# Constants filled in the set-up, weights turned behind the router, and queries and keys sent part by part in 1 KB pieces

## The chip, the cores and the metric

One core of one Trainium2 chip. The metric is the device time of one execution in microseconds, the median of the runs shown. In profile rows PE is TensorE's matmul, PEld its weight load, DVE VectorE, ACT ScalarE, POOL GpSimd and SP SyncE; a name with a q behind it is the engine's instruction queue, where it issues DMAs.

## The reference

`x` is 16 rows of 512 tokens with 128 numbers each, float32. Four layers are added to it in turn, each on a layer-normalised x:

1. a router layer: per row the 128 tokens with the highest router score are replaced by their mirror token (`output.at[topk_index].set(x[l - 1 - topk_index])`); the attention in front of it is overwritten in full, so only scores, choice and mirror count;
2. a mixture of 8 experts with one expert to a token: layernorm with the expert's own gain and offset, 128 to 512, relu, 512 to 128, residual;
3. attention with 16 heads of 8 numbers over 512 tokens: q, k, v from `w_qkv`, a rotation of q and k by cosine and sine, softmax, `w_out`;
4. the same mixture of experts again.

## The kernel before

The program is a series of blocks; within a block every engine has its own list of instructions, written out by hand or with a loop, and the lists meet only by semaphores. A block ends when all engines are through. `hold` (lines 54 to 57) is a wait with a count behind it.

**Set-up** (`setup`, lines 195 to 405). SP loads x in four quarters into `tiles`, then the expert weights. POOL makes constants (lines 270 to 291), then waits for the router and multiplies x by it (line 300). PE turns small inputs and mirrors rows; DVE takes statistics of each quarter (line 365), norms, sums the scores (line 358) and picks 128 per row with `max` and `match_replace` (lines 397 to 399).

**Route** (`route`, lines 448 to 680). Tokens go in 8 chunks of 8 tiles. DVE first copies `taken` (line 593), then for each chunk adds the mirrored tokens (line 599), takes statistics (line 605) and norms; ACT normalises (line 550), PE turns and multiplies with the centroids, DVE gives each token a row of its expert's region (`place`), and POOL scatters each tile to `sorted_rows` by an indirect DMA (line 677), 64 of them. POOL's list begins with row numbers, with `fill_pads` (line 438: 16 x 256 zeros per partition) and with two copies that widen the table of angles (line 668). Before their chunks, PE and ACT turn `w_qkv`, `w_out` and the widened table into `wt`, `wp` and `turn_t` (lines 532 to 540 and 573 to 584). SP stores dump rows (line 504), and SP and ACT store pads behind each region (`send_pads`, line 446) once the counts are known.

**Experts** (`experts`, lines 698 to 858, run twice). 72 blocks of 128 tokens: SP loads a block (line 741, six blocks ahead), DVE copies the expert's `w1` (line 752), PE turns, multiplies up (line 797) and down (line 806), ACT applies relu (line 837), DVE adds and POOL sends the rows to their places (line 846). In the first run POOL also clears the memory of attention (`clear`, lines 682 to 696): `val` three times, and `q_t` and `k_t` three times each, one behind each of its first sends.

**Attention** (`attention`, lines 860 to 1456), 16 rows b. PE projects a row into q and k, plain and turned (two each), and v, five projections through one bank `p_b`, which ACT empties after each (`projected`, lines 1235 to 1249). `rotate_and_split` (lines 959 to 971) multiplies by cosine and sine, adds, and splits the float32 sum into three bfloat16 parts. POOL does it for q and k of every row, but DVE does k of row 0. `spread` (lines 976 to 989) stores the three parts of q (k = 0) or of k (k = 1) to HBM in one DMA, waits for the landing, and reads them back in 12 DMAs of 64 KB, each to 8 partitions, so that the parts stand below each other in `q_t` or `k_t`. SP does this for row b + 2 while row b is computed, ACT for k of row 0. SP's list for a row is: `maxima(b, 1)`, a load of xr, a load of xb, `spread` of q, `spread` of k, `maxima(b + 1, 0)` (lines 1006 to 1019). `maxima` sends six small copies of the negated maxima into `q_t` (line 1003). On PE a row is 16 steps of four tiles: a tile of maxima for row b + 1 (line 1344), which DVE reduces (line 1123), scores of row b (line 1316), which ACT takes to exponentials, and values (line 1330). The first maxima of a row wait for all of its spreads (line 1340), the first scores for the six copies (line 1313):

```python
                            if n == 0:
                                for k in range(2):
                                    pe.wait_ge(rows_in[k], 192 * (b + 1))
...
                            if s % 8 == 0 and k == 0:
                                pe.wait_ge(neg_in[s // 8], 96 * b + 96)
```

Of the kernel before, what the change touches and what calls it, by code (L numbers as in the profile page):

```python
# [149 lines left out]
def build(nc, x, router_w, router_b, w_qkv, w_out, cent, ln_g, ln_b, w1, b1, w2, b2, rope, out):  # L150
# [18 lines left out]
    with ctx:  # L169
# [22 lines left out]
        val_set, rows_set = sem("val_set"), sem("rows_set")  # L192


        def setup():


            with ExitStack() as own:
# [32 lines left out]
                with nc.Block(no_gpsimd_drain=True) as block:  # L231
# [36 lines left out]
                    def _(pool):  # L268
# [22 lines left out]
                        pool.sem_inc(const_ready, 1)  # L291

# [143 lines left out]
        def fill_pads(pool, pads, ready):  # L436

            pool.memset(pads[:, :, 0:2 * D], 0.0).then_inc(ready, 1)
            pool.iota(pads[:, :, 2 * D].bitcast(I32), [[P, pads.shape[1]]], base=T, channel_multiplier=1).then_inc(ready, 1)

# [7 lines left out]
        def route(rows, tiles, taken):  # L448
# [10 lines left out]
            with ExitStack() as own:  # L459
# [13 lines left out]
                pads = sb("pads", [P, E + DUMP, ROW], to=own)  # L473
# [22 lines left out]
                with nc.Block(no_gpsimd_drain=True) as block:  # L496

                    @block.sync
                    def _(sp):

                        sp.wait_ge(pad_ready, 3)
# [8 lines left out]
                    def _(pe):  # L510
# [20 lines left out]

                        pe.wait_ge(w_in, 48)
# [8 lines left out]
                        chunk(0)  # L541
                        with pe.Fori(1, CHUNKS) as r:
                            chunk(r)

                    @block.scalar
                    def _(act):
# [25 lines left out]
                        act.dma_start(wraw[:, 3, :], w_out).then_inc(w_in, 16)  # L572
                        act.wait_ge(w_done, 1)
# [11 lines left out]
                        chunk(0)  # L585
                        with act.Fori(1, CHUNKS) as r:
                            chunk(r)
                        act.wait_ge(pad_ready, 3)
# [72 lines left out]
                    def _(pool):  # L661
# [19 lines left out]

        def clear(pool, i):

            if i < 0:
                for k in range(3):
                    pool.memset(val[k][:], 0.0).then_inc(val_set, 1)
                hold(pool, val_set, 3, passed)
                for k in range(3):
                    by_head = val[k][:, 0:TPB * H * NV].rearrange("p (j h d) -> p j h d", j=TPB, d=NV)
                    pool.memset(by_head[:, :, :, DH:DH + 1], 1.0).then_inc(val_set, 1)  # L690
            if i < 5:
                k = (i + 1) // 2
                if i % 2:
                    pool.memset(q_t[k][:], 0.0).then_inc(rows_set, 1)
                else:
                    pool.memset(k_t[k][:].bitcast(F32), TWO_ONES).then_inc(rows_set, 1)

        def experts(n, rows, dst):

            with ExitStack() as own:  # L700
# [31 lines left out]
                with nc.Block(no_gpsimd_drain=True) as block:  # L732
# [98 lines left out]
                    def _(act):  # L831
# [8 lines left out]
                        over_blocks(act, RING, relu, 0)  # L840

                    @block.gpsimd
                    def _(pool):
# [4 lines left out]
                        if n == 0:  # L848
                            clear(pool, -1)

                        def send_and_clear(i, k):
                            send(i, k)
                            if n == 0 and isinstance(i, int) and i < RING:
                                clear(pool, i)
# [648 lines left out]
```

## Time and profile before

| | us |
|---|---|
| median of 3 runs (range) | 1482.3 (1480.86 to 1483.75) |
| profiled execution: device time | 1482.0 |
| its span in the profile | 1479.7 |
| PE busy | 1203.0 (81%) |
| DVE busy | 1123.5 (76%) |
| ACT busy | 897.8 (61%) |
| POOL busy | 662.6 (45%) |

The span runs from the first to the last recorded instruction. A row of the order of time gives the start, the duration, the engine, the line of the code, the operation, what it writes and reads with its shape, and how often it stands merged in the row; in brackets the idle time of its engine before it and what ended that.

### The profile page before, as it was taken

How to read it: one execution, taken by the hardware profiler on the slowest of the kernel's cores; microseconds unless marked ns; L12 is line 12 of the kernel's file. 1: busy time of each engine (PE TensorE's matmuls, PEld its weight loads, DVE VectorE, ACT ScalarE, POOL GpSimd, SP SyncE). 2: the span in 40 equal slices, each digit the busy share in tenths (PEclk: the TensorE clock that was granted, in tenths of full speed). 3: DMA queues.
4: the chain of work that ended last, by engine and by line, in shares of the span. 5: the costliest groups of instructions: out<-in, count | busy, mean ns of one | idle time of the engine just before them, and what ended most of it. 6: DMA issues, size and time to landing. Idle time of an engine off the chain costs nothing. (4 is left out here: it accounts for less than half of the span.)

```text
span 1479.7 us, 32861 instructions
## 1 busy us (share of the span) xinstructions
PE 1203.0 (81%) x8239; PEld 623.9 (42%) x8240; DVE 1123.5 (76%) x3348; ACT 897.8 (61%) x2012; POOL 662.6 (45%) x772
## 2 busy tenths in 40 slices
PE   5246379994379989989989989999999988839998
PEld 4135369992012223323323323323322322229998
DVE  6898476663388898898899889889889887136665
ACT  3257335561007777777777777777777777705555
POOL 3127775554144234535635635534544521154555
PEclk7555589996559999999999999999999999958999
DMA  8022423330332233133123123223323210023332
GB/s 243 0 84 103 132 74 100 103 101 26 71 65 58 40 64 80 43 53 90 56 53 87 57 65 69 67 58 66 72 54 66 67 44 7 18 73 99 102 103 81
DMA packets 92186, 107.04 MB, mean 72 GB/s; under 512 B 12523, under 2 KB 77348, under 8 KB 92068
## 3 DMA queue, kind: packets, MB, share of 16 engines
q1 hardware_dynamic: 77984, 76.79, 22.3%
q0 software_dynamic: 10752, 26.30, 5.3%
q10 hardware_dynamic: 3332, 2.56, 0.7%
q8 instruction: 52, 0.85, 0.2%
q14 instruction: 66, 0.54, 0.1%
HBM read 61.74 MB, written 43.07 MB: 71 GB/s over the span
## 5 line engine op out<-in xcount | busy, mean ns | idle before, releaser
L1123 DVE TENSOR_REDUCE neg<-p_max 128x1 f32<-128x512 f32 x1024 | 679.2, 682 | 123.4 <-PE p_max L1344 122.4
L1259 ACT ACTIVATE prob<-p_s 128x512 f32<-128x512 f32 x1024 | 563.0, 599 | 239.7 <-PE p_s L1316 232.1
L1344 PE MATMUL p_max<-k_t,q_t 48*128 48x512 bf16 x1024 | 336.4, 397 | 62.0 <-DVE neg L1123 36.4
L1316 PE MATMUL p_s<-q_t,k_t 64*128 64x512 bf16 x1024 | 334.2, 385 | 28.7 <-ACT prob L1259 27.4
L1330 PE MATMUL p_o<-prob,val 128*32 128x512 f32 x2048 | 273.4, 605 | 10.5 <-ACT o_t L1265 9.5
L837 ACT ACTIVATE hid<-p_hid,pack 128x128 f32<-128x128 f32 x576 | 164.2, 368 | 171.5 <-PE p_hid L797 171.5
L1344 PEld LDWEIGHTS p_max<-k_t,q_t 48*128 48x128 bf16 x1024 | 71.8, 94 | 387.5 <-DVE neg L1123 337.5
L797 PE MATMUL p_hid<-xn_t,w_blk 128*128 128x128 f32 x1152 | 157.1, 281 | 4.6 <-DVE w_blk L752 2.5
L806 PE MATMUL p_res<-w_sb,hid 128*128 x1152 | 156.3, 279 | 1.4 <-DVE res L764 1.1
L752 DVE COPY w_blk<-w_sb 128x512 f32 x144 | 74.7, 519 | 103.2 <-PE p_hid L797 78.9
L797 PEld LDWEIGHTS p_hid<-xn_t,w_blk 128*128 128x128 f32 x1152 | 144.4, 197 | 5.6 <-DVE w_blk L752 3.2
L806 PEld LDWEIGHTS p_res<-w_sb,hid 128*128 128x128 f32 x1152 | 142.0, 194 | 4.6 <-issue 2.6
L1066 POOL DMA_INDIRECT sorted<-image,x_row x64 | 63.4, 991 | 149.5 <-DVE x_row L137 133.9
L1031 POOL TENSOR_SCALAR hn<-xb,n_scale,n_bias 128x128 f32<-128x128 f32 x64 | 28.9, 463 | 221.0 <-DVE n_bias L112 220.6
L1316 PEld LDWEIGHTS p_s<-q_t,k_t 64*128 64x128 bf16 x1024 | 76.7, 93 | 110.1 <-ACT prob L1259 106.2
L846 POOL DMA_INDIRECT out_dram<-res,x_ids x72 | 71.0, 986 | 81.1 <-DVE res L764 73.8
L846 POOL DMA_INDIRECT x<-res,x_ids x72 | 71.6, 994 | 65.9 <-DVE res L764 57.9
L677 POOL DMA_INDIRECT sorted<-tiles,row_i x64 | 62.4, 975 | 42.9 <-issue 40.8
L1380 PE MATMUL p_b<-hn_t,wp 128*128 128x512 f32 x128 | 77.0, 686 | 2.9 <-ACT raw_t L1249 2.1
L962 POOL TENSOR_TENSOR by_cos<-raw_t,turn_t 128x512 f32<-128x512 f32 x31 | 39.6, 1278 | 87.1 <-ACT raw_t L1249 83.0
L1330 PEld LDWEIGHTS p_o<-prob,val 128*32 128x32 f32 x2048 | 41.9, 108 | 86.1 <-issue 83.2
L790 PE MATMUL p_xn<-ident,x_blk 128*128 128x128 f32 x144 | 40.8, 283 | 38.5 <-DMA x_blk<-sorted 38.5
(225 smaller groups left out, 1548.0 us busy)
## 6 DMA issues: line engine op xcount, KB each, us to landing
x_blk<-sorted SPq DMA_DIRECT2D x144, 128.5 KB, 2.0
q_t<-kept SPq DMA_DIRECT2D x192, 64.0 KB
kept<-parts SPq DMA_DIRECT2D x31, 384.0 KB, 2.7
k_t<-kept SPq DMA_DIRECT2D x180, 64.0 KB
xb<-x SPq DMA_DIRECT2D x16, 256.0 KB, 3.8
xr<-x SPq DMA_DIRECT2D x16, 256.0 KB, 3.2
q_t<-neg_t SPq DMA_DIRECT2D x192, 4.0 KB
sorted<-pads SPq DMA_DIRECT2D x2, 1028.0 KB, 7.1
```

Source lines behind the costliest of these rows:

```text
L752: dve.tensor_copy(w1_blk[:, k % 2:k % 2 + 1, :], w1_sb[:, bass.ds(e, 1), :]).then_inc(w1_ready, 1)
L797: last = pe.matmul(p_hid[k % 2][:, c, :], w1_blk[:, k % 2, c * P:(c + 1) * P], xn_t[:, k % 2, :], start=True, stop=True)
L806: last = pe.matmul(p_res[k % 2][:, 0:D], hid[:, k % 2, c, :], w2_sb[:, bass.ds(e * FC + c, 1), :], start=(c == 0), stop=(c == FC - 1))
L837: last = act.activation(hid[:, k % 2, c, :], p_hid[k % 2][:, c, :], ACT.Relu, bias=b1_t[:, bass.ds(e * FC + c, 1)])
L846: pool.indirect_dma_start(dst, bass.IndirectOffsetOnAxis(ids[:, k % RING:k % RING + 1], 0), res[:, k % RING, :], None).then_inc(out_sent[k ...
L1066: pool.indirect_dma_start(rows, bass.IndirectOffsetOnAxis(row_i[par][:, j:j + 1], 0), image[par][:, j, :], None).then_inc(sent[par], 16)
L1123: dve.tensor_reduce(neg[:, j, 2 * g + a:2 * g + a + 1], max_bank(n)[:], AX.X, ALU.max, negate=True)\
L1259: act.activation(prob[s % 2][:, k, :], p_s[k % 2][:], ACT.Exp, scale=SCALE)\
L1316: pe.matmul(p_s[k % 2][:], k_t[b % 3][rows, h // 2, t * P:(t + 1) * P], q_t[b % 3][rows, h // 2, :], start=True, stop=True).then_inc(s_don ...
L1330: last = pe.matmul(p_o[VW * j:VW * (j + 1), :], val[b % 3][:, at:at + VW], prob[s % 2][:, j, :], start=(t == 0), stop=(t == TPB - 1))
L1344: pe.matmul(max_bank(n)[:], q_t[b % 3][rows, g, j * P:(j + 1) * P], k_t[b % 3][rows, g, :], start=True, stop=True).then_inc(max_done, 1)
L1380: last = pe.matmul(p_b[:], wp[:, i // 2, i % 2, :], hn_t[:], start=True, stop=True)
```

## The change

Constants: `pads` (one tile, made once), `q_t[0]`, `k_t[0]` and the three `val` are allocated ahead of the set-up. POOL fills the pads behind its constants; DVE fills `val`, `q_t[0]`, `k_t[0]` at the head of its list. In the first expert stage `clear` is gone; ACT copies `q_t[0]` to `q_t[1]` and `q_t[2]` and `k_t[0]` to `k_t[1]` and `k_t[2]` by DMA behind blocks 8, 16, 24 and 32, and its first 36 blocks are written out instead of 6.

Route: the weights and the table are turned behind the chunks, on PE and on ACT, which also takes over the two widening copies.

Attention: row 0's projections go to five banks, DVE reads its two from PSUM, and `spread` sends each part once it is split: a 128 KB store of 1 KB pieces, a wait for it, and that part's 6, 4 or 2 spreads. The second pad fill before the last rows is gone.

```diff
@@ setup, POOL
                         pool.sem_inc(const_ready, 1)
+                        pool.memset(pads[:, :, 0:2 * D], 0.0).then_inc(rows_set, 1)
@@ setup, DVE, ahead of its first statistics
+                        for k in range(3):
+                            dve.memset(val[k][:], 0.0).then_inc(val_set, 1)
+                        dve.memset(q_t[0][:].bitcast(F32), 0.0).then_inc(rows_set, 1)
+                        dve.memset(k_t[0][:].bitcast(F32), TWO_ONES).then_inc(rows_set, 1)
+                        dve.wait_ge(val_set, 3)
+                        for k in range(3):
+                            by_head = val[k][:, 0:TPB * H * NV].rearrange("p (j h d) -> p j h d", j=TPB, d=NV)
+                            dve.memset(by_head[:, :, :, DH:DH + 1], 1.0).then_inc(val_set, 1)
@@ route, PE (ACT likewise, ahead of its turning)
+                        chunk(0)
+                        with pe.Fori(1, CHUNKS) as r:
+                            chunk(r)
                         pe.wait_ge(w_in, 48)
...
-                        chunk(0)
-                        with pe.Fori(1, CHUNKS) as r:
-                            chunk(r)
@@ route, ACT
+                        act.wait_ge(w_in, 48)
+                        for n in range(2):
+                            act.activation(wide[:, n].rearrange("p j (r d) -> p j r d", d=DH),
+                                           rot[:, :, n * DH:(n + 1) * DH].unsqueeze(2).broadcast_to((P, TPB, H, DH)),
+                                           ACT.Copy).then_inc(wide_ready, 1)
                         act.wait_ge(w_done, 1)
@@ route, POOL
-                        fill_pads(pool, pads, pad_ready)
-                        hold(pool, w_in, 48, passed)
-                        for n in range(2):
-                            pool.tensor_copy(wide[:, n].rearrange("p j (r d) -> p j r d", d=DH),
-                                             rot[:, :, n * DH:(n + 1) * DH].unsqueeze(2).broadcast_to((P, TPB, H, DH)))\
-                                .then_inc(wide_ready, 1)
-                        hold(pool, pad_ready, 3, passed)
+                        pool.iota(pads[:, :, 2 * D].bitcast(I32), [[P, pads.shape[1]]], base=T, channel_multiplier=1)\
+                            .then_inc(pad_ready, 1)
+                        hold(pool, pad_ready, 2, passed)
@@ experts, ACT
+                            if n == 0 and isinstance(i, int) and i in (8, 16, 24, 32):
+                                of, k = ((q_t, 1), (q_t, 2), (k_t, 1), (k_t, 2))[i // 8 - 1]
+                                act.dma_start(of[k][:], of[0][:]).then_inc(rows_out, 16)
-                        over_blocks(act, RING, relu, 0)
+                        over_blocks(act, RING if n else 6 * RING, relu, 0)
+                        if n == 0:
+                            act.wait_ge(rows_out, 64)
@@ experts, POOL
-                        if n == 0:
-                            clear(pool, -1)
...
-                        over_blocks(pool, 0 if n else RING, send_and_clear, 0)
+                        over_blocks(pool, 0, send, 0)
@@ attention, rotate_and_split
-                    e.wait_ge(proj_ready, PROJ * b + 2 * k + 2)
-                    o.mark(e.tensor_tensor(by_cos[k][:], raw_t[k][0][:], turn_t[0][:], ALU.mult))
-                    o.run(e.tensor_tensor(by_sin[k][:], raw_t[k][1][:], turn_t[1][:], ALU.mult))
+                    raw = raw_t[k]
+                    if b == 0 and k == 1:
+                        raw = p_s
+                        e.wait_ge(proj_done, 3)
+                    else:
+                        e.wait_ge(proj_ready, PROJ * b + 2 * k + 2)
+                    o.mark(e.tensor_tensor(by_cos[k][:], raw[0][:], turn_t[0][:], ALU.mult))
+                    if b == 0 and k == 1:
+                        e.wait_ge(proj_done, 4)
+                    o.run(e.tensor_tensor(by_sin[k][:], raw[1][:], turn_t[1][:], ALU.mult))
...
                     o.run(e.tensor_copy(parts[k][:, 0, :], rest[k][:]))
+                    e.sem_inc(parts_ready[k], 1)
...
                     o.run(e.tensor_copy(parts[k][:, 1, :], rest[k][:]))
+                    e.sem_inc(parts_ready[k], 1)
@@ attention, spread
-                    hold(queue, parts_ready[k], b + 1, passed)
                     hold(queue, s_done, GH * STEPS * (b - 2), passed)
...
-                    queue.dma_start(kept[b % 2][k], parts[k][:]).then_inc(parts_out[k], 16)
-                    hold(queue, parts_out[k], 16 * (b + 1), passed)
                     kept_rows = kept[b % 2][k].rearrange("(a g d) s t -> a s d g t", a=2, d=DH)
-                    for a in range(2):
+                    for part in range(PARTS):
+                        hold(queue, parts_ready[k], PARTS * b + part + 1, passed)
+                        queue.dma_start(kept[b % 2][k][:, part, :], parts[k][:, part, :]).then_inc(parts_out[k], 16)
+                        hold(queue, parts_out[k], 16 * (PARTS * b + part + 1), passed)
                         for n in range(6):
-                            at = a * SLOT + n * DH
-                            queue.dma_start(to[at:at + DH, :, :], kept_rows[a, order[n]]).then_inc(rows_in[k], 16)
+                            if order[n] == part:
+                                for a in range(2):
+                                    at = a * SLOT + n * DH
+                                    queue.dma_start(to[at:at + DH, :, :], kept_rows[a, part]).then_inc(rows_in[k], 16)
@@ attention, ACT and PE
+                            p_proj = p_b if b else (p_b, p_a, p_s[0], p_s[1], p_o)[i]
...
-                                if s in (2, 3, 4, 5) and valid(c + 2):
+                                if s in (2, 3, 4, 5) and valid(c + 2) and (b + 2 or s < 4):
```

## Rows read from the trace of the kernel before

**Rows 1.** Stretch, its length, busy us per engine, granted clock, DMA share, GB/s.

```profile
443.10:1261.00 817.90, 744.51 (x4962) 238.06 (x4962) 711.77 (x1818) 610.96 (x1149) 360.60 (x454) 1.00 0.27 60
```

**Rows 2.** Order of time: set-up, DVE; and DVE's one fill, in attention.

```profile
7.52 3.19 DVE L365 BATCH_NORM_STATS2 st<-tiles 128x6 f32<-128x128 f32 x16 [7.39 <-DMA tiles<-in_L_attn_a_x_dram]
...
344.27 0.10 DVE L1096 MEMSET st<- 128x48 f32 x1
```

**Rows 3.** Order of time: the route's start, its first scatter, and ACT's last chunk.

```profile
74.63 3.66 DVE L593 COPY taken<-region_e 128x8 f32<-128x8 f32 x1 [0.53 <-PEq L231]
74.73 3.54 POOL L438 MEMSET pads<- 128x4096 f32 x1
...
78.33 2.92 DVE L599 SCALAR_TENSOR_TENSOR tiles<-mirrored,chosen,tiles 128x128 f32<-128x128 f32 x8
...
86.38 2.19 DVE L599 SCALAR_TENSOR_TENSOR tiles<-mirrored,chosen,tiles 128x128 f32<-128x128 f32 x8
...
103.23 1.17 POOL L677 DMA_INDIRECT sorted<-tiles,row_i  x1 [23.70 <-issue]
...
163.13 0.57 ACT L557 ACTIVATE h_t<-p_t 128x512 f32<-128x512 f32 x1
```

**Rows 4.** Groups of instructions: POOL's 64 scatters of the route.

```profile
L677 POOL DMA_INDIRECT sorted<-tiles,row_i x64 | 62.4, 975 | 42.9 <-issue 40.8
```

**Rows 5.** Order of time: both expert stages, first loads and last sends.

```profile
187.36 56.68 SPq L741 DMA_DIRECT2D x_blk<-sorted  x27
...
201.72 3.96 DVE L752 COPY w_blk<-w_sb 128x512 f32 x1
...
341.42 0.95 POOL L846 DMA_INDIRECT x<-res,x_ids  x1 [0.73 <-DVE res L764]
...
1330.37 14.06 SPq L741 DMA_DIRECT2D x_blk<-sorted  x9
...
1476.65 0.97 POOL L846 DMA_INDIRECT out_dram<-res,x_ids  x1 [0.71 <-issue]
```

**Rows 6.** DMA issues by line: count, KB each, median us to landing.

```profile
sorted<-pads SPq DMA_DIRECT2D x2, 1028.0 KB, 7.1
```

**Rows 7.** Order of time: the start of attention, row 0.

```profile
358.22 2.07 PE L1380 MATMUL p_b<-hn_t,wp 128*128 128x512 f32 x2 [0.69 <-ACT raw_t L1249]
...
365.10 0.61 POOL L966 CAST parts<-rest 128x512 bf16<-128x512 f32 x1 [0.17 <-POOL rest L964]
...
366.48 1.11 DVE L962 TENSOR_TENSOR by_cos<-raw_t,turn_t 128x512 f32<-128x512 f32 x1 [10.35 <-ACT raw_t L1249]
...
373.32 4.61 SPq L989 DMA_DIRECT2D q_t<-kept  x12
...
378.38 4.43 ACTq L989 DMA_DIRECT2D k_t<-kept  x12
...
392.76 1.01 PE L1344 MATMUL p_max<-k_t,q_t 48*128 48x512 bf16 x3 [24.19 <-DMA k_t<-kept]
```

**Rows 8.** Order of time: one row of attention, POOL and SP, and the next row's scores.

```profile
673.98 0.61 POOL L966 CAST parts<-rest 128x512 bf16<-128x512 f32 x1 [0.17 <-POOL rest L964]
...
679.18 0.34 SPq L983 DMA_DIRECT2D kept<-parts  x1
681.55 4.12 SPq L989 DMA_DIRECT2D q_t<-kept  x12
...
688.41 0.35 SPq L983 DMA_DIRECT2D kept<-parts  x1
...
695.38 4.38 SPq L989 DMA_DIRECT2D k_t<-kept  x12
699.88 21.96 SPq L1003 DMA_DIRECT2D q_t<-neg_t  x12
...
709.08 0.37 PE L1316 MATMUL p_s<-q_t,k_t 64*128 64x512 bf16 x1
```

**Rows 9.** The instructions that write q_t: duration min, median, max in ns.

```profile
L1003 SPq DMA_DIRECT2D q_t<-neg_t x192: 572/573/1086, 433.9 to 1257.0; - x192
```

More of the change, by code:

```diff
@@ L572, in _ @@
                         act.dma_start(wraw[:, 3, :], w_out).then_inc(w_in, 16)
+                        chunk(0)
+                        with act.Fori(1, CHUNKS) as r:
+                            chunk(r)
+                        act.wait_ge(w_in, 48)
[3 more added lines that the diff above has]
+                                           ACT.Copy).then_inc(wide_ready, 1)
                         act.wait_ge(w_done, 1)
@@ L584, in _ @@
                             act.activation(turn_t[n][:], p_wide[n][:], ACT.Copy).then_inc(turn_ready, 1)
[L585 to L588, printed above, removed]
+                        act.wait_ge(pad_ready, 2)
                         send_pads(act, 1, rows, pads, pads_known, pads_out)
@@ L680, in _ @@
                         pool.sem_inc(passed, 1)
[L682 to L696, printed above, removed]
         def experts(n, rows, dst):
@@ L900, in attention @@
                 tables = table_memory(1, own)
-                pads = sb("pads1", [P, E, ROW], to=own)
                 neg = sb("neg", [P, TPB, H], to=own)
@@ L1069, in row @@
                         def row(b, par, half, valid, c):
-                            if c == B + 1:
-                                fill_pads(pool, pads, pad_ready)
                             if valid(c - 2) or valid(c + 2):
@@ L1239, in projected @@
                                 need(act, o_done, STEPS * (b - 2))
+                                if b == 0:
+                                    act.wait_ge(rot_step0, 2)
                                 act.activation(by_head(val[b % 3])[:, :, :, 0:DH],
-                                               p_b[:].rearrange("p (j h d) -> p j h d", j=TPB, d=DH), ACT.Copy)\
-                                   .then_inc(proj_ready, 1)
+                                               p_proj[:].rearrange("p (j h d) -> p j h d", j=TPB, d=DH), ACT.Copy)\
+                                   .then_inc(proj_ready, 1 if b else 3)
                                 return
@@ L1248, in projected @@
                                 act.wait_ge(rot_step, 2 * ROT_STEPS * (b - 1) - (0 if k or b == 1 else ROT_STEPS) + 3)
[L1249 removed]
+                            act.activation(raw_t[k][i % 2][:], p_proj[:], ACT.Copy).then_inc(proj_ready, 1)
                         def h_by_feature(b):
@@ L1370, in project @@
                         def project(b, i):
-                            shared("b", (proj_ready, PROJ * b + i + 1))
+                            p_proj = p_b
+                            if b == 0:
+                                p_proj = (p_b, p_a, p_s[0], p_s[1], p_o)[i]
+                                reader["b"] = (proj_ready, PROJ)
+                            else:
+                                shared("b", (proj_ready, PROJ * b + i + 1))
                             if i == 4:
                                 for j in range(TPB):
-                                    last = pe.matmul(p_b[:, j * P:(j + 1) * P], hn_t[:, j * P:(j + 1) * P],
+                                    last = pe.matmul(p_proj[:, j * P:(j + 1) * P], hn_t[:, j * P:(j + 1) * P],
                                                      wt[:, 2 * D:3 * D], start=True, stop=True)
@@ L1379, in project @@
                                     pe.wait_ge(hnT_ready, b + 1)
-                                last = pe.matmul(p_b[:], wp[:, i // 2, i % 2, :], hn_t[:], start=True, stop=True)
+                                last = pe.matmul(p_proj[:], wp[:, i // 2, i % 2, :], hn_t[:], start=True, stop=True)
                             last.then_inc(proj_done, 1)
@@ L1461, in build @@
         wp = sb("wp", [P, 2, 2, D])
+        pads = sb("pads", [P, E + DUMP, ROW])
+        q_t = [sb("q_t0", [P, H // 2, L], BF16)]
+        k_t = [sb("k_t0", [P, H // 2, L], BF16)]
+        val = [sb(f"val{k}", [P, TPB * H * NV + VW - NV]) for k in range(3)]
         with ExitStack() as first:
@@ L1467, in build @@
             route(sorted_rows[0], tiles, taken[0])
-        q_t = [sb(f"q_t{k}", [P, H // 2, L], BF16) for k in range(3)]
-        k_t = [sb(f"k_t{k}", [P, H // 2, L], BF16) for k in range(3)]
-        val = [sb(f"val{k}", [P, TPB * H * NV + VW - NV]) for k in range(3)]
+        q_t += [sb(f"q_t{k}", [P, H // 2, L], BF16) for k in (1, 2)]
+        k_t += [sb(f"k_t{k}", [P, H // 2, L], BF16) for k in (1, 2)]
         experts(0, sorted_rows[0], x2)
```

19 lines of the change are left out of this document (4 added, 15 removed).

## The prediction

> **What bounds the kernel now.** I read the stretches of the span first, then the order of time inside each stretch that the change touches, and asked of each which wait ends last. The largest stretch is the sixteen rows of attention, 818 us with TensorE at full clock and both PE and DVE over 85% busy [rows 1]. Nothing in the change makes that work shorter; it can only make it wait. The four other stretches each hang on one chain:
>
> The set-up's chain is DVE: its first statistics start when the first quarter of x has landed, at 7.52, and everything up to the router follows them [rows 2]. DVE is idle for the 7.39 us before [rows 2].
>
> The route's chain begins with DVE and ends with POOL. DVE's copy of 8 numbers takes 3.66 us, beside POOL's fill of the pads, which takes 3.54 [rows 3]; the eight statistics steps behind it take 2.92, the next eight 2.19 [rows 3]. POOL's first scatter starts at 103.23 after 23.70 us idle, and the 64 scatters then follow one another with only issue gaps between them [rows 3, 4]. So whatever the first one gains, the stage gains.
>
> The first expert stage does the same 72 blocks as the second, but from the first load to the last send it takes 341.42 - 187.36 = 154.06 us, the second 1476.65 - 1330.37 = 146.28 [rows 5]. A weight copy of DVE that took 3.96 us lies beside one of POOL's clears [rows 5].
>
> Attention starts with a wait of 24.19 us of PE for the last rows of k_t [rows 7]. Before it stand five projections through one bank (each waits 0.69 for ACT to empty it), the split of q on POOL and k on DVE, a store each, and 12 spreads each [rows 7].
>
> **The change, part by part.**
>
> *Constants in the set-up.* POOL's pad fill (3.54 [rows 3]) moves behind POOL's constants, where POOL waits for the router, which DVE copies only after its first statistics (7.52 + 3.19 [rows 2]): nothing. DVE gets three fills of 599, two of 2048 and three of 64 numbers, 6085 per partition. No row shows a large fill on DVE. POOL's rate, 3.54/4096, gives 5.3 us; the one DVE fill in the trace, 0.10 for 48 [rows 2], gives 12.7 if all of it were per number. DVE has the 7.39 us, less a few tenths in which the block begins, so the statistics start 0 to 6 us late, and all of a delay reaches the end. The 0.10 must be mostly a fixed cost (eight of them 0.4 to 0.8), so I take an end near 7.8: **+0.3**. The Trainium skill's page "VectorE: DVE Perf Modes" (Zero memsets can be issued as uint32) has a fill take one cycle a number, whatever its type; at the page's 0.96 GHz that is an estimate of 6.3 us, by which the fills would end before x lands and the sum below would be -15.5. No row shows it; the one fill that the trace has, taken per number, would make that sum -9.5.
>
> *The route.* Without the fill, DVE's copy has two short iotas of POOL beside it, and the statistics start about 75.0 instead of 78.33: 3.3. The two copies to `wide` leave POOL, so the first eight steps should take 2.19: 0.7 more. **-4.0** (0 to -4.4: the copy cannot gain more than its 3.66). The weights' turning goes behind the chunks on ACT and PE. ACT is done with its last chunk at about 163.7 [rows 3], some 20 us before the last scatter (103.23 and 64 of about 1.27 after it end at 185); two wide copies, the turns and their evacuations are under 10 us, and the pads that ACT sends behind them stay within that cover. Without it they would cost all 10. SP's dump stores start 3.5 us earlier and nobody waits for them.
>
> *The expert stage.* POOL's nine clears go, so the stage should last what its twin lasts: -7.8. What comes in: four 1 MB copies inside SBUF, issued by ACT behind blocks 8, 16, 24 and 32. The nearest row is a 1028 KB store, 7.1 us to landing [rows 6]. A load is issued six blocks ahead and used about three blocks after, at 2.03 us a block (146.28/72), so it can lose some 4 us unseen; four copies cost 0 if hidden, and 4 x 3 if each held up one load by nearly its length. They share 16 engines with loads that come once in 2 us, which is nearer the first end: +0.3. The 36 unrolled blocks on ACT and the rolled sends on POOL I cost at nothing, hidden by PE. Together **-7.5**.
>
> *Attention's start.* For row 0 the five projections go to five banks: PE runs them without the four waits of 0.69, and DVE reads p_s directly. q's first part is ready 0.7 earlier, at 365.0 instead of the full split at 370.6, so SP's first store goes 5.9 us earlier. The first projection ended at 358.22 - 0.69; with 2.05 each and no waits the third ends about 361.6 and the fifth at 365.7. DVE starts at 361.6 instead of 366.48 [rows 7], and ACT's store of k's first part goes at about 366.4, behind its copy of val. What is left is the spreads: 24 of them took from 373.32 to the maxima at 392.76, less 1.5 of start and landing some 0.75 each [rows 7]. Starting at 367 they could be done by 385; with a store's landing between parts on each queue, half covered by the other queue's spreads, I put PE's first maxima at 384.7: **-8.0** (-5 if the stores are not covered, -11 if wholly).
>
> *The rows of attention.* This is the open part. From row -1 on SP sends both halves, and each of its stores is now followed by a wait for its landing with the spreads of the part before still in the ring: six stores a row, not two. Queued behind this on SP is `maxima(b+1, 0)`, six small copies that the scores at the head of the next row wait for, and with the last k spread also the next maxima. In the row shown, q's first part is split at 674.6, SP's last spread is out at 699.8, the maxima go at once, and the row ends at 709.08 [rows 8]. So the new chain has 709.1 - 674.7 = **34.4 us**. Its length: a store of 384 KB with its landing takes 681.55 - 679.18 = 2.37 [rows 8]; one of 128 KB, with the start-up of the spreads behind it, I take at 1.85. Twelve spreads and a store took 695.38 - 681.55 = 13.83 here [rows 8], so a spread is at most 0.96; the start of attention gave 0.75, with the same 1 KB pieces and nothing else on the engines, and is the nearer; I take 0.78. Six stores are 11.1, the 22 spreads that a store behind them waits for 17.2; the last two spreads' issue and the six maxima copies 0.7 + 6 x 0.57 [rows 9] and about 1.2 to land: 5.3. Sum 33.6, 0.8 inside the row. The ends: 29.7 (stores 1.5, spreads 0.7) and 40.6 (2.37 and 0.96). A row's own scatter is of the order of that 0.8, so some of the 14 rows will be late; 0.3 each: **+4**.
>
> POOL issues two more increments a split and waits for nothing new in time; the pad fill of row 17 lay beside a wait of DVE: nothing.
>
> Sum: 0.3 - 4.0 - 7.5 - 8.0 + 4 = -15.2, against the profiled execution's own 1482.0 (span 1479.7 and 2.3 around it), which is 0.3 below the median of 1482.3: **1467 us**.
>
> **The rivals.** *SP's chain becomes the row (slower).* Place: the neg copies at the head of each row. For it: SP already issued the maxima right behind its last spread in the row shown, and each store must get through a ring with spreads. Against: the chain starts 4.5 us before the whole split is done, and k's parts are all ready when SP comes to them. It decides from 34.4 us on, at 14 us of time for each us over; the gains of 19.2 are used up at 35.8. If each of the four added stores costs its whole 2.37 and the early start brings nothing, the old chain of 30.5 (674.7 to a landing at 699.88 + 5.3) becomes 40.0, which is 5.6 late and 78 us. With half of that start kept it is 37.8, 3.4 late: 1482 - 19 + 48 = 1511. [...] Chance 0.18 for over 36.0 us, and 0.08 for 35.6 to 36.0, where the sum ends within 0.2% of no change.
>
> *The start gains little.* The spreads are bound by the engines that serve them, not by their queue, and the small stores wait in the same rings: -5 instead of -8, about 1470. For it: with both queues at work the 24 still needed 0.75 each. Chance 0.12.
>
> *DVE's fills run into the statistics.* At 0.10/48 a number they end near 13: +6, about 1473. Chance 0.07.
>
> *The change doesn't do what it says in the route.* The copy of 3.66 us waited for something else than the fill; then the route gains under 1: about 1470. Chance 0.05.
>
> **How the numbers follow.** The forecast has 0.50, with 1461 to 1473 as its own range (rows 0 to 8, start -5 to -11). The three small rivals lie inside 1459 to 1476. 0.2%, about 3 us, is what a measurement of this kernel can tell from no change. Faster by more: 0.50 + 0.12 + 0.07 + 0.05 = 0.74; within: 0.08; slower: 0.18. The range has to reach into the slower case until no more than 2 in 10 is left out: 1459 to 1486.
>
> **What would show it.** Right: DVE's copy at 74.6 under 0.5 us and the first scatter near 99; expert stages of equal length; first maxima near 373 (392.76 less all the shifts up to there); in the rows, SP's maxima copies issued near the row's end, and PE's scores with little wait for them. Wrong: rows longer than 54 us, with PE waiting for q_t<-neg_t or k_t<-kept at their heads; DVE's first statistics well behind 8 us; loads of x_blk waited for beside ACT's copies. The forecast falls if the rows lengthen by over 1.4 us each.

## The result and the profile after

The changed kernel is slower: 1496.33 us (median of 4 runs, 1488.05 to 1502.05) against 1481.58 for the kernel before (4 runs beside it), a ratio of 1.0093 (95% interval 1.0051 to 1.0134). Its profiled execution took 1488.05, with a span of 1486.3; it is the fastest of the four, so what is read from it understates the loss of the median.

I cut every profile at the same seven events: DVE's copy at the route's head, the first load of each expert stage, its last send, and in attention the first maxima and the first scores. "Start" is attention up to its first maxima, "row -1" lies between these and the first scores, "rows, tail" is the rest up to the second expert stage. Lengths in us, each the difference of two starts in the order of time ("three" and "one" say how many increments GpSimd gives per split):

| kernel | set-up | route | experts 0 | start | row -1 | rows, tail | experts 1 | span |
|---|---|---|---|---|---|---|---|---|
| before | 74.6 | 112.7 | 154.1 | 51.3 | 50.3 | 887.3 | 146.3 | 1479.7 |
| changed | 73.4 | 108.8 | 152.0 | 49.4 | 53.7 | 900.4 | 145.9 | 1486.3 |
| a: only row 0 in parts | 74.5 | 108.6 | 151.6 | 50.6 | 50.3 | 890.8 | 145.5 | 1475.1 |
| b: all rows whole (three) | 74.6 | 108.7 | 151.1 | 45.0 | 50.4 | 892.2 | 145.9 | 1470.6 |
| c: copies by ScalarE | 74.4 | 108.7 | 146.6 | 51.0 | 53.8 | 927.8 | 146.1 | 1511.1 |
| d: before, rows in parts | 73.8 | 112.9 | 153.6 | 50.7 | 53.2 | 912.3 | 146.8 | 1506.0 |
| e: b and c (three) | 73.5 | 108.7 | 146.1 | 47.8 | 50.4 | 894.8 | 147.1 | 1471.3 |
| f: e, keys in parts | 73.2 | 108.8 | 146.5 | 49.6 | 54.4 | 942.9 | 145.5 | 1523.6 |
| g: e, queries in parts | 74.2 | 108.7 | 146.5 | 48.1 | 50.4 | 892.3 | 146.3 | 1469.2 |
| h: e, stores by GpSimd | 73.8 | 108.7 | 146.0 | 50.1 | 51.5 | 939.6 | 146.4 | 1519.1 |
| i: e, fill in the route | 73.4 | 112.2 | 147.0 | 48.6 | 50.4 | 894.3 | 146.6 | 1475.0 |
| j: e, one increment | 73.8 | 108.7 | 146.8 | 48.5 | 50.3 | 887.1 | 146.5 | 1464.4 |
| k: e, stores first | 74.2 | 108.8 | 146.0 | 47.4 | 50.3 | 891.3 | 145.5 | 1466.3 |
| l: before again | 73.8 | 112.8 | 153.7 | 52.6 | 50.3 | 887.7 | 145.2 | 1478.7 |
| m: changed again | 73.7 | 108.8 | 152.6 | 49.6 | 53.7 | 910.6 | 145.3 | 1497.0 |
| n: changed again | 74.5 | 108.7 | 151.6 | 50.1 | 54.3 | 925.5 | 146.4 | 1514.0 |

Up to the first maxima the change gains 392.76 - 383.63 = 9.1 us. From there to the second expert stage it loses 3.4 + 13.1. So four places are to be read.

**Set-up and route**, order of time, DVE and POOL (answers to [rows 2, 3]):

```profile
3.19 1.76 DVE L364 MEMSET q_t<- 128x2048 f32 x1 [0.38 <-issue]
...
7.10 0.34 DVE L369 MEMSET val<- 128x64 f32 x3
7.39 3.19 DVE L375 BATCH_NORM_STATS2 st<-tiles 128x6 f32<-128x128 f32 x16
...
73.41 0.29 DVE L602 COPY taken<-region_e 128x8 f32<-128x8 f32 x1 [0.53 <-PEq L231]
...
97.89 1.17 POOL L682 DMA_INDIRECT sorted<-tiles,row_i  x1 [24.21 <-issue]
```

The fills are through when x lands; the copy takes 0.29 instead of 3.66, and the first scatter is 5.3 us earlier, 1.2 of it from the set-up.

**The first expert stage**, order of time around ScalarE's first 1 MB copy: PE's turning of each block, whose starts normally lie 1.90 apart.

```profile
203.74 0.55 ACTq L831 DMA_DIRECT2D q_t<-q_t  x1
...
206.81 0.27 PE L779 MATMUL p_xn<-ident,x_blk 128*128 128x128 f32 x1
...
209.23 0.33 PE L779 MATMUL p_xn<-ident,x_blk 128*128 128x128 f32 x1
...
212.46 0.27 PE L779 MATMUL p_xn<-ident,x_blk 128*128 128x128 f32 x1
...
214.63 0.27 PE L779 MATMUL p_xn<-ident,x_blk 128*128 128x128 f32 x1
```

The distances are 2.42, 3.23 and 2.17: 2.1 us more than three times 1.90. Behind the other three copies the same sum is 1.5, 1.2 and 2.1. The stage lasts 152.0, its twin 145.9, so the four copies and what goes with them cost some 6.

**Attention's start**, order of time, SP, and PE's first maxima (answers to [rows 7]):

```profile
357.78 0.33 SPq L980 DMA_DIRECT2D kept<-parts  x1
359.58 2.12 SPq L986 DMA_DIRECT2D q_t<-kept  x6
361.81 0.35 SPq L980 DMA_DIRECT2D kept<-parts  x1
369.84 1.38 SPq L986 DMA_DIRECT2D q_t<-kept  x4
371.33 0.34 SPq L980 DMA_DIRECT2D kept<-parts  x1
377.30 0.61 SPq L986 DMA_DIRECT2D q_t<-kept  x2
...
383.63 1.01 PE L1340 MATMUL p_max<-k_t,q_t 48*128 48x512 bf16 x3 [28.01 <-DMA k_t<-kept]
```

The first store is through 1.8 us after its issue. The second, behind six spreads on each of two queues, takes 8.0 until the next spread goes; the third 6.0. The 24 spreads last 359.58 to 383.63, 24.1 us, against 19.4 before, where each half is stored whole.

**One row of attention**, order of time, SP (answers to [rows 8]):

```profile
672.21 0.34 SPq L980 DMA_DIRECT2D kept<-parts  x1
673.99 2.02 SPq L986 DMA_DIRECT2D q_t<-kept  x6
676.12 0.35 SPq L980 DMA_DIRECT2D kept<-parts  x1
680.80 1.31 SPq L986 DMA_DIRECT2D q_t<-kept  x4
...
691.45 0.34 SPq L980 DMA_DIRECT2D kept<-parts  x1
696.05 1.54 SPq L986 DMA_DIRECT2D k_t<-kept  x4
...
701.14 0.61 SPq L986 DMA_DIRECT2D k_t<-kept  x2
701.86 18.79 SPq L1000 DMA_DIRECT2D q_t<-neg_t  x12
```

From the first store to the maxima's copies it is 29.65 us here, 30.3 on average of 15 rows. And PE now waits at the heads of rows, as the waits of the rows say (us in total, times, longest):

```profile
PEld p_s L1312 <- DMA q_t<-neg_t: 11.9, 11, 2.4
```

PE had no such wait before. That is the first rival of the prediction.

### The profile page after: what moved, and what is told of

Read it like the earlier page. It is cut to its first block and busy times, and to the rows that moved or that the text cites. A ratio compares the mean times of both kernels' runs of the same rounds, so it can differ in the third digit from the quotient of the medians.

```text
span 1486.3 us, 33073 instructions
## 1 busy us (share of the span) xinstructions
PE 1200.7 (81%) x8239; PEld 617.3 (42%) x8240; DVE 1120.7 (75%) x3356; ACT 897.4 (60%) x2012; POOL 640.0 (43%) x756
## 5 line engine op out<-in xcount | busy, mean ns | idle before, releaser
L741 DVE COPY w_blk<-w_sb 128x512 f32 x144 | 62.0, 431 | 107.8 <-PE p_hid L786 79.4
L1381 PE MATMUL p_b<-hn_t,wp 128*128 128x512 f32 x122 | 70.8, 664 | 0.7 <-ACT hn_t L1273 0.7
```

What stands on the lines that cost most here:

```text
L1381: last = pe.matmul(p_proj[:], wp[:, i // 2, i % 2, :], hn_t[:], start=True, stop=True)
```

## The experiments

**a, b: the rows whole again.** In a, `spread` from row 1 on stores once; in b, row 0 too.

```diff
-for part in range(PARTS):
-    hold(queue, parts_ready[k], PARTS * b + part + 1, passed)
-    queue.dma_start(kept[b % 2][k][:, part, :], parts[k][:, part, :])...
-    hold(queue, parts_out[k], ...)
-    (this part's spreads)
+hold(queue, parts_ready[k], PARTS * (b + 1), passed)
+queue.dma_start(kept[b % 2][k], parts[k][:])...
+hold(queue, parts_out[k], ...)
+(all 12 spreads)
```

> The changed kernel, but only row 0 is sent part by part; rows 1 to 15 are stored whole and spread in 12 as before. Theory (SP's store-wait-spread chain is what the rows lost): from the first scores to the second expert stage's first load 887 us as in the kernel before instead of 900, and row -1 50.3 instead of 53.7, so 16.5 less than the changed kernel's profiled 1488.1: 1471.5 us. Rival (the rows lost it to something else in the change, such as where the tiles now lie or POOL's increments): the rows stay at about 900 and the time at 1488 to 1500.

> The changed kernel with every row, row 0 too, stored whole and spread in 12. Theory (in row 0 the second and third store wait behind the spreads, which eats nearly all that the earlier first store gives): first maxima 0 to 2 us later than with row 0 in parts, so 1472 to 1474. Rival (parts are worth what the forecast took, some 6 us, even so): 1477 or more.

Measured: a 1479.11, ratio 0.9972 (0.995 to 0.9994), against 1.0093 of the changed kernel; b 1478.72, 0.996 (0.9941 to 0.998). Row -1 is back at 50.3 and PE's wait is gone; the rows come to 891 and 892, not quite 887. a's time is 7.6 above the one that was expected. b's is as high as its rival asked for, yet no higher than a's, so row 0's parts are not worth the rival's 6 us. In row 0 b's expectation missed too: its first maxima come earlier than with parts, not up to 2 us later. Over the seven profiles with row 0 whole and the change's other parts (b, e to j) the start is 45.0 to 50.1, mean 48.2; over a, c and the three of the changed kernel 49.4 to 51.0, mean 50.1. With parts the first store goes some 4 to 5 us earlier behind the last send (23.0 to 23.6 against 27.4 to 28.3), but from the first spread's issue to the first maxima it is 24.0 to 25.8 us against 15.0 to 19.5. As the same 24 whole spreads take 15.0 us in b and 19.5 in f and h, they are no fixed quantity.

**c: ScalarE computes the copies.**

```diff
-act.dma_start(of[k][:], of[0][:]).then_inc(rows_out, 16)
+act.activation(of[k][:, 2 * at:2 * at + 2, :].bitcast(F32), of[0][:, 2 * at:2 * at + 2, :].bitcast(F32), ACT.Copy)...
```

> The changed kernel, but ScalarE copies q_t and k_t in 16 activations of 512 numbers behind blocks 2 to 32, instead of four 1 MB DMAs. Theory (the four DMAs hold up the loads and the sends of the expert stage, about 1.5 us each): the stage from the first load to the last send falls from 152.0 to 146 to 147, the time by 5 to 6 against the changed kernel's 1496. Rival (the 6 us are lost to something else, such as ScalarE's 36 written-out blocks): the stage stays at 152.

Measured: the stage is 146.6, as the theory says, so the DMAs cost 5.4 us there. The time is not lower, as was expected, but 1506.48, ratio 1.0114 (1.0072 to 1.0157), an interval that overlaps the changed kernel's: the rows of the profiled execution took 927.8, on which more under m and n. How a copy holds a block up is not shown; the waits around it have no releaser in the profile.

**d: the kernel before with rows in parts, and nothing else.** The same `spread` as in the change, from row 1 on, and with it the change's two added increments a split.

> The kernel before, with parts sent one by one from row 1 on and nothing else of the change. Theory (SP's chain): row -1 3 us and the rows about 13 us longer, 1481.6 + 16 = 1498 us. Rival (the rows lost it to another part of the change): 1480 to 1485.

Measured: 1506.38, ratio 1.0116 (1.0066 to 1.0165); row -1 53.2 and rows 912.3. Sending in parts, with these increments, loses by itself, whatever else is changed; what part of it the increments have is read from j.

**e: both repairs.**

> The changed kernel with both repairs: every row stored whole and spread in 12, and ScalarE's 16 activations in place of the four 1 MB DMAs. Theory (the change lost in the rows, in row 0's sending and in the copies, and gained in the rest): set-up and route 183, first expert stage 146.5, start 45, row -1 50.4, rows 887 to 892, second expert stage 146: 1459 to 1464 us, 1.2 to 1.6% under the kernel before. Rival (the gains of the two repairs do not add up, since an earlier stage hands the lost time on): 1468 or more.

Measured: 1472.45, ratio 0.992 (0.9906 to 0.9933). Set-up to row -1 come out within 1 us of what was expected, but for the start, 47.8 instead of 45; the rows are 7 us longer than before, and that was not explained until j. So the time is 8 us above the 1464 at most that was expected.

**f and g: four stores a row, on either side.** In f the test in `spread` is `if k == 0 or b == 0:` for the whole form, in g `if k == 1 or b == 0:`.

> The kernel with both repairs, but from row 1 on the keys are sent part by part, the queries whole: four stores a row. Theory (what counts is when SP's chain is through): the first key store waits behind 12 spreads, the chain ends 30 to 31 us after the first part of the queries is split, as with six stores, so the rows lose as much: 897 to 925 from the first scores to the second expert stage, and PE waits for the maxima's copies. Rival (each added store costs its own share): two of four added stores, so half of the loss, 893 to 905, and about the same as its mirror image, queries in parts and keys whole.

> The kernel with both repairs, but from row 1 on the queries are sent part by part, the keys whole: four stores a row, as in its mirror image. Theory (what counts is when SP's chain is through): the queries start 4 us earlier and the key store waits behind two spreads only, so the chain ends about 22 us after the first part is split, earlier than with whole rows (25), and the rows lose nothing: 887 to 892, 1459 to 1464 us. Rival (each added store costs its own share): half of the loss, 893 to 905.

Measured: f 1523.36, ratio 1.0266 (1.0228 to 1.0305), rows 942.9; g 1470.99, ratio 0.9915 (0.9896 to 0.9934), rows 892.3. Four stores a row cost nothing in g and some 50 us in f, so their count does not decide; when SP's chain is through does. f, order of time, SP and PE:

```profile
745.68 4.13 SPq L987 DMA_DIRECT2D q_t<-kept  x12
750.06 0.35 SPq L991 DMA_DIRECT2D kept<-parts  x1
759.45 2.01 SPq L997 DMA_DIRECT2D k_t<-kept  x6
...
772.19 18.67 SPq L1011 DMA_DIRECT2D q_t<-neg_t  x12
...
775.04 0.37 PE L1351 MATMUL p_max<-k_t,q_t 48*128 48x512 bf16 x1 [2.20 <-DMA k_t<-kept]
777.03 0.39 PE L1323 MATMUL p_s<-q_t,k_t 64*128 64x512 bf16 x2 [1.62 <-DMA q_t<-neg_t]
777.57 1.93 PE L1337 MATMUL p_o<-prob,val 128*32 128x512 f32 x8
```

Here 128 KB of keys lie behind twelve spreads and take 9.4 us until the next spread goes; PE waits twice, and the eight matmuls after it take 1.93, where 1.06 is usual. The stretches of 5 us around it show the granted clock (third number from the end) below 1.00 after that pause, so a part of them at the level of 1.2 GHz:

```profile
769.00:774.00 5.00, 3.49 (x32) 0.92 (x28) 4.38 (x11) 3.26 (x6) 4.69 (x10) 1.00 0.27 55
774.00:779.00 5.00, 2.34 (x12) 0.40 (x12) 1.57 (x4) 1.08 (x2) 0.00 (x0) 0.86 0.01 4
779.00:784.00 5.00, 4.47 (x28) 1.27 (x24) 3.63 (x11) 3.75 (x8) 0.00 (x0) 0.80 0.02 3
```

So a wait costs more than its length.

In g, 384 KB of keys lie behind two spreads and take 3.1:

```profile
661.83 0.34 SPq L991 DMA_DIRECT2D kept<-parts  x1
...
676.60 0.34 SPq L982 DMA_DIRECT2D kept<-parts  x1
679.73 4.10 SPq L987 DMA_DIRECT2D k_t<-kept  x12
685.19 3.69 SPq L1011 DMA_DIRECT2D q_t<-neg_t  x6
```

The chain is 23.4 in this row instead of 30. Of f's size I was wrong: it lost more than the six-store kernel, not as much. g's rows are as expected, its time 7 us above, as in e.

**h: the stores on another queue.** From row 1 on GpSimd issues them, with a semaphore for each part and a wait for the spreads of the row before.

```diff
+e.dma_start(kept[b % 2][k][:, part, :], parts[k][:, part, :]).then_inc(parts_sent[k][part], 16)
```

> The kernel with both repairs, but from row 1 on all parts are sent one by one, and GpSimd issues the six stores from its own queue behind each split; SP only waits for them and issues the spreads. Theory (a store lands late because it lies behind SP's own spreads in one queue): landing in 2 to 3 us, the chain is through 23 to 25 us after the first part is split, and the rows lose nothing: 887 to 895. Rival (the spreads keep the DMA engines busy, and a store waits for them from whatever queue): landing in 4 us or more, a chain of about 30 us, and rows of 897 to 925.

Measured: 1521.1, ratio 1.0249 (1.0231 to 1.0268), rows 939.6, and for neither reason. From SP's first spread to the maxima's copies it was 23.5 us in the row at 679.59 (27.9 in the changed kernel's row above), and PE waits for no copy and no key. Yet a store does not land sooner from another queue. The second one of this row, issued at 680.69 while SP's first six spreads go out (679.59 to 681.6), took (this store alone)

```profile
DMA to landing us min/median/max: 5.2/5.2/5.2
```

where the changed kernel's second store, issued by SP at 676.12 behind six spreads, took 4.6; the medians over 14 rows are 5.3 and 4.7. So the rival was right for such a store: it waits for spreads in flight, from whatever queue. The chain is shorter because the third and the sixth store go out before SP's spreads of the part ahead of them (the third at 683.90, these spreads at 685.99).

The rows are lost elsewhere. DVE is busy 732 us of 840, 50.9 for each row of 58.4; in e 710 of 810, 47.7 for 54.35. GpSimd's longer list puts its work beside other instructions of DVE, and one of 32 numbers that takes 0.18 in e becomes this:

```profile
748.16 1.34 DVE L1151 TENSOR_TENSOR neg_r<-neg,neg_p 128x32 f32<-128x32 f32 x1
...
748.27 1.18 POOL L975 TENSOR_TENSOR rest<-rest,parts 128x512 f32<-128x512 f32 x1
```

Both end at 749.5. PE then waits for DVE, and as in f the granted clock falls (order of time, PE; stretch):

```profile
753.34 0.61 PE L1361 MATMUL p_max<-k_t,q_t 48*128 48x512 bf16 x1 [1.69 <-DVE neg L1138]
...
750.00:755.00 5.00, 2.27 (x12) 0.41 (x12) 5.00 (x15) 1.19 (x2) 3.11 (x5) 0.56 0.43 90
```

Over 450 to 1290 it is 0.96 in h and 0.99 in e. How the loss divides between DVE's waits and the clock behind them was not tried, and what the shorter chain alone is worth in time stays open.

**i: the fill back in the route.**

```diff
-pool.memset(pads[:, :, 0:2 * D], 0.0)...   (set-up)
+pool.memset(pads[:, :, 0:2 * D], 0.0)...   (route)
```

> The kernel with both repairs, and the fill of the pads put back to the head of GpSimd's list in the route. Theory (the fill holds up VectorE's copy of 8 numbers beside it): the copy takes about 3.6 us instead of 0.29, the first scatter comes 3.3 us later and the route is 112 instead of 108.7 us. Rival (the order of the weights' turning or the two widening copies made the gain): the route stays at 108.7 to 109.

Measured: 1476.78 in one run; copy and first scatter, order of time:

```profile
73.42 3.66 DVE L601 COPY taken<-region_e 128x8 f32<-128x8 f32 x1 [0.53 <-PEq L231]
...
101.27 1.17 POOL L682 DMA_INDIRECT sorted<-tiles,row_i  x1 [24.11 <-issue]
```

The scatter is 3.4 us later than in the changed kernel, and the route is 112.2. The fill held the copy.

**j: one increment a split**, as in the kernel before.

```diff
 o.run(e.tensor_copy(parts[k][:, 0, :], rest[k][:]))
-e.sem_inc(parts_ready[k], 1)
...
 o.run(e.tensor_copy(parts[k][:, 1, :], rest[k][:]))
-e.sem_inc(parts_ready[k], 1)
```

> The kernel with both repairs, and one increment a split as in the kernel before instead of three. In the repaired kernels a steady row takes 54.35 us, in the profile of before 54.08. Theory (the added increments on GpSimd cost it): 54.1 a row, 4 us less in all. Rival (something else, such as where the tiles lie, or no difference between the kernels but one between chips): 54.35.

Measured: **1467.89**, ratio 0.9899 (0.9882 to 0.9915), the lowest of all, though the interval overlaps those of e and g. Eight steady rows as one stretch (columns as in [rows 1]), of e and then of j:

```profile
665.60:1100.40 434.80, 396.98 (x2656) 129.69 (x2656) 382.79 (x985) 322.48 (x608) 209.40 (x264) 1.00 0.30 65
```

```profile
664.00:1096.70 432.70, 395.84 (x2658) 129.65 (x2658) 380.77 (x985) 322.61 (x609) 209.75 (x264) 1.00 0.29 65
```

That is 54.35 and 54.09 a row. In a, b, g and k, with three increments, eight steady rows give 54.34 to 54.36 each; in before and l, with one, 54.08 and 54.09. GpSimd's and DVE's rows in one split, order of time, of e and then of j:

```profile
835.05 0.61 POOL L964 CAST parts<-rest 128x512 bf16<-128x512 f32 x1 [0.17 <-POOL rest L963]
835.19 0.50 DVE L1163 COPY image<-tok_id 128x4 int32<-128x4 int32 x1
...
835.92 1.17 POOL L966 TENSOR_TENSOR rest<-rest,parts 128x512 f32<-128x512 f32 x1 [0.26 <-POOL parts L964]
...
836.79 0.33 DVE L1126 CAST neg_p<-neg 128x32 bf16<-128x32 f32 x1
```

```profile
832.83 0.61 POOL L963 CAST parts<-rest 128x512 bf16<-128x512 f32 x1 [0.17 <-POOL rest L962]
833.20 0.27 DVE L1161 COPY image<-tok_id 128x4 int32<-128x4 int32 x1
833.62 1.16 POOL L964 TENSOR_TENSOR rest<-rest,parts 128x512 f32<-128x512 f32 x1 [0.18 <-POOL parts L963]
...
834.58 0.24 DVE L1124 CAST neg_p<-neg 128x32 bf16<-128x32 f32 x1
```

An increment makes GpSimd's gap 0.26 instead of 0.18. That moves the split against DVE. Its copy of 4 numbers ends with GpSimd's cast in both kernels (835.69 and 835.66, 833.47 and 833.44), but starts 0.14 behind it in e and 0.37 in j; its cast ends with GpSimd's subtraction (837.12 and 837.09, 834.82 and 834.78) and starts 0.87 and 0.96 behind it. So in e the copy takes 0.23 more and the cast 0.09, and over seven steady rows the means of the two differ by 0.22 and 0.08: together 0.30, beside the 0.26 a row. (Once in e, at 673.13, the cast takes 0.92; from 600 to 1150 that is one of 20.) The rows of the kernels with three increments and a chain that is through in time (a, b, e, g, i, k) stand at 891 to 895, in j at 887.1: 4 to 8 us, 5 on average, for four instructions a row that nobody waits for. That the collision is how they cost it is read from these rows, not tried by itself.

**k: stores first, no spread between them.**

```diff
+for part in range(PARTS):
+    hold(queue, parts_ready[k], PARTS * b + part + 1, passed)
+    queue.dma_start(kept[b % 2][k][:, part, :], parts[k][:, part, :])...
+hold(queue, parts_out[k], 16 * PARTS * (b + 1), passed)
 (all 12 spreads)
```

> The kernel with both repairs, and three stores of 1 KB pieces to a half in every row, each as soon as its part is split, with no spread between them; the 12 spreads follow the last landing. Theory (what costs is a store's landing behind spreads, not the number or the size of the stores): the rows lose nothing against whole ones (892 to 895), and attention's start gains up to 1 us. Rival (small stores cost by themselves): six stores a row as in the changed kernel, so rows of 900 or more.

Measured: 1473.78, ratio 0.9941 (0.9922 to 0.996), rows 891.3, start 47.4. Six stores of 1 KB pieces cost nothing against two whole ones, as a, b and e have them (891 to 895); what cost in the changed kernel is that five of the six are waited for behind spreads sent in between.

**l: the kernel before again.**

> The kernel before, once more, for its profile beside these. If the 0.27 us a row between the repaired kernels and the kernel before are the kernels' own, its steady row is 54.05 to 54.1; if they are the chip's, 54.35. The 24 spreads of attention's start took 19.4 us in the one profile there is.

Measured: 1480.51. Its stores of the queries at 680.0 and 1112.7 give 54.09 a row, so the 0.26 is the kernels' own.

**m, n: the changed kernel again.**

> The changed kernel once more, for the profile of another execution. Theory (the executions differ in how late SP's chain is through): first store to the maxima's copies longer than the 30.2 us on average of the first profile where the time is longer, some 14 us of time for each us, and all of the difference in the rows from -1 on. Rival (the slower executions lose it elsewhere, in the expert stages or at the start): rows as in the first profile, 954 from the first maxima to the second expert stage.

> The changed kernel once more, on the same terms: a longer time goes with a longer chain on SP and with more waiting of PE for the maxima's copies, and set-up, route and the two expert stages stay within 1 us of the first profile. Rival: the rows stay and another stage moves.

Measured: 1498.74 and 1515.75. Set-up, route and both expert stages are within 1.1 us of the first profile; the rows are 910.6 and 925.5. SP's chain is on average 31.0 and 31.5 us, against 30.3 in the first profile; PE's waits for the maxima's copies grow with it, here of m, then of n:

```profile
PEld p_s L1312 <- DMA q_t<-neg_t: 20.7, 15, 2.1
```

```profile
PEld p_s L1312 <- DMA q_t<-neg_t: 24.0, 14, 2.9
PE p_max L1340 <- DMA k_t<-kept: 8.6, 8, 2.3
```

(at n's start the queries came last, so all 8.6 of its waits for keys are at later rows). c's 31.7 and d's 30.9 go with rows of 927.8 and 912.3. So 0.7 us of chain, from the first profile to m, are 10 us of rows, and 1.2 us, to n, are 25: some 15 to 20 for each. The clock has a part in that, as in f: over 450 to 1290 the granted clock is 1.00 in before, 0.99 in the first profile and in m, 0.97 in n and in c. Why the chain's length differs between executions of one program is not shown.

## Why the prediction was wrong, step by step

The mechanism that turned a gain into a loss was the prediction's first rival, SP's chain as the row: without the parts in the rows, and nothing else, a is at 0.9972 instead of 1.0093. This rival had a chance of 0.18 and 0.08 for the band below; the forecast had 0.50. But two gains of the sum fell short as well, and one cost was put at nothing. Against the terms of the sum, on the first profile of the changed kernel:

- **Set-up**, +0.3: measured -1.2. The statistics start at 7.39 instead of 7.52, so the fills hid wholly. The rest is no clear gain, as it lies within the set-up's scatter: 73.8 to 74.6 with the old set-up (before, d, l), 73.2 to 74.6 with the new one. 2048 numbers took 1.76 us, 599 took 0.56: the end near 7.8 was well placed (7.44). By the page's rate (the Trainium skill, "VectorE: DVE Perf Modes", Zero memsets can be issued as uint32) 2048 numbers would be an estimate of 2.1; the measured 1.76 decides.
- **Route**, -4.0: measured -3.9. i shows the cause as it was named. The copy ended with the fill, and the same is seen in h's subtraction and in e's copy and cast. The Trainium skill, "SBUF — State Buffer" (SBUF: two separate sides), has the two engines share a pair of ports that, for those DVE instructions that need it, one engine holds for its whole instruction while the other is blocked; the trace agrees (in e 835.19 + 0.50 = 835.69 beside 835.05 + 0.61 = 835.66).
- **First expert stage**, -7.5: measured -2.1. The clears were worth what their twin said (146.6 in c); the failed term is the copies, taken at +0.3 and 5.4 in fact. Its upper end was 12. A 1 MB DMA was judged by loads that come only every 2 us; each held up two or three blocks, by 1.2 to 2.1 us together.
- **Attention's start**, -8.0: measured -1.9. The store went 6.0 us earlier against the last send (predicted 5.9), the first maxima only 1.9. The failed step is "with a store's landing between parts on each queue, half covered by the other queue's spreads": the second store took 8.0, and 24 spreads lasted 24.1 instead of 18. Even the end of -5 was too good. The small rival, by which stores wait for the engines that serve the spreads, had the better mechanism here, as h shows, and its -5 was too good as well. Five banks without parts gave -3.3 (48.2 against 51.5, the mean of before, d and l).
- **Rows**, +4: measured +16.5 in the first profile, +27 in m and +42 in n. The chain itself was worked out well: first store to maxima's copies by the prediction's prices is 11.1 + 17.2 + 0.7 = 29.0; the row shown took 29.65, and the means of the profiles are 30.3 to 31.5. The failed step is "0.3 each", what lateness costs a row. The 1.3 us by which the mean of 30.3 is longer, 4% of a chain of 34, are more than the 0.8 of room. By the prediction's own numbers 2.2 us over its 33.6 use up the gains, and its range for the chain reaches to 40.6: a chance of 0.50 was too high for that. The price of lateness was too low, some 15 to 20 and not 14, with the clock lower behind a wait. And the gains, 9.1 and not 19.2, put the break-even lower still. In the rival's own price 0.7 is counted twice: the maxima go at 699.88, so the old chain ends 4.6 behind that and not 5.3, which takes some 10 off its 78 us.
- **GpSimd's increments**, "waits for nothing new in time", so nothing: some 5 us of the 16.5, by j.

The sum over these steps: 1467 - 1.5 + 0.1 + 5.4 + 6.1 + 12.5 - 0.4 (second expert stage) = 1489.2, against the profiled 1488.05. That the rest of the median lies in the rows is what m and n suggest. That j comes to the forecast's 1467 is chance, as its rows have no parts.

The Trainium skill's rule to coalesce many small transfers ("DMA: Bandwidth & Descriptors", Rules for kernel authors) speaks against sending in parts, but k and g show that it was not the small stores that cost. What bears on the loss is the same page's section "Queues, rings and completion order", by which each DMA engine takes descriptors in the order of the ring; the trace agrees, with 1.8 us for a store of 128 KB that lies behind nothing, 4.7 behind six spreads and 9.4 behind twelve. It is not all: in h the store lay in another queue than the six spreads and took 5.2.

## What to carry to other kernels

Before sending in parts, ask what is still in flight when the next store goes: a store that is waited for belongs ahead of the bulk that it does not need (k, g), not behind it (f), and another queue did not get it past that bulk (h). A chain that fills nearly all of its room is no small cost but a risk, since each us over it is paid once a row, and its scatter from execution to execution (30.3 to 31.5) was larger than the room (0.8). A gain in one stage and a loss in another hide each other in the total: a table of stage lengths told more here than any ratio.

## What the runs showed of the hardware that was not expected

An increment on GpSimd took 0.08 us, and four of them a row made rows 0.26 longer, with GpSimd busy under half of the time. A DVE copy of 4 numbers took 0.50 where it started 0.14 behind a GpSimd cast of 0.61, and 0.27 where it started 0.37 behind it. A 128 KB store beside six 64 KB spreads took 5.2 us from another queue and 4.6 from the same one. The same 24 spreads took 17.6 to 19.5 us in e to h, whose code is the same up to there, and 15.0 in b, which differs from them in the expert stage's copies alone. Waits of PE of 1.2 to 2.2 us at the head of a busy row lay in or just ahead of stretches with a granted clock of 0.56 to 0.86.
